# The head of a cross-attention sublayer: from two blocks and one loop to one block with three engines sharing the weights, keys and values

## The chip, the cores and the metric

The kernel runs on one core of one Trainium2 chip. The metric is the device time of one execution in microseconds; the kernel before takes 3425.08 us, the median of three runs (3424.62 to 3426.75). One execution was taken by the profiler as well.

## What is computed

A decoder of four layers works on eight sequences of 256 tokens by 256 features, each layer with attention, cross-attention and a feed-forward part, twelve sublayers in all. The change touches one of them, the cross-attention of layer 1, called L1X. Its context has 64 tokens per sequence. Queries and output go through an int8 rounding by row, on the activations and on the weights:

```
def _qdq(x):
    s = max(max(abs(x), axis=-1) / 127.0, 1e-8)
    return clip(round(x / s), -127.0, 127.0) * s

q = _qdq(x) @ _qdq(wq).T + bq          # [B, 256, 256]
kv = cond @ wkv.T + bkv                # cond: [B, 64, 256]
k, v = split(kv)                       # 16 heads of 16 columns each
attn = softmax(q k^T / sqrt(16))       # over the 64 context tokens
out = _qdq(attn v) @ _qdq(wp).T + bp   # then x = layernorm(x + out)
```

The weights wq and wp must be rounded and turned (transposed) once; keys and values of all eight sequences must be made once; the rest is done for each sequence.

## The kernel before, in words

The five engines run queues of their own, in an order written out by hand, and wait for each other on semaphores. A `nc.Block()` ends with all engines meeting; `S.clear()` is a block of its own on GpSimd (POOL) that sets the sublayer's semaphores to zero. SyncE (SP) only issues the load of the next sublayer's weights, at the start of the first block of a sublayer.

`sublayer_l1_cross` has three blocks, with a clear between them.

The first is the head. VectorE rounds wq and wp (`quantize_rows`, L1911 to L1917), writes the mask columns of `Vall` (L1994), adds the bias to the keys (L1998), and for each of eight sequences adds the bias to the values (L2003) and writes them in two interleaved halves with a scale of 0 or 1 per partition (L2005), so that one 128 by 34 block holds a pair of heads and two columns for the softmax sums. It then scales the first x (`row_scales`, L1923 to L1925). TensorE makes the keys of all sequences (512 columns), then the values of eight sequences into banks 2 to 5, then turns the rounded weights (L2030), then the first rounded x, then the first queries. ScalarE copies the turned weights (L2041), rounds x by way of int16 (`act_xq`, L1930 and L1933) and copies x and the queries (L216, L1969). POOL lays each sequence's context out twice (L2050).

The second block has POOL alone: `pool_keys_values` writes `kd`, the keys of one sequence spread by a head mask (two products of 512 columns, L1974), and copies that sequence's values to `Vd` (L1976).

The third is the loop of slots. A slot u is one half of the tokens and one half of the heads of a sequence, so four slots (U) are one sequence. TensorE issues in slot u: scores u+1 (L2069), the turn of the probabilities u-1 (L2078), the values u-2 (L2090); in the first slot of a sequence also the turn of the next x and the output projection of two sequences ago, in the second the next queries, in the fourth the turn of the outputs. VectorE takes the maximum and subtracts it (L2161, L2164), forms outputs in slot 1 (L2175, L2176) with their scales (L1923 to L1925, into `oscale`), the residual and its statistics in slot 2 (L2185), the scales of an x in slot 3, and the normalised result (L282) in slot 0. ScalarE does the exponential (L2136), the copy of turned probabilities (L2129) and the roundings. POOL makes the next sequence's `kd` and `Vd` once `scores_made` and `o_made` say that all four slots of the last sequence are done, then the residual's bias `Xb` (L2214), then the inverse root for the norm (`pool_rstd`, L331).

The lines named L1912, L1913 are the scale and its inverse of a weight; L347 is the helper `project` (matrix products over two halves of the features); L178 is the start of a block.

Of the kernel before, what the change touches and what calls it, by code (L numbers as in the profile page):

```python
# [15 lines left out]
P = 128  # L16
SEQS = 8
TOK = 256
TT = TOK // P
DM = 256  # L20
# [1845 lines left out]
def sublayer_l1_cross(core, n, prefetch):  # L1866
# [13 lines left out]
    with Sublayer(core, n) as S:  # L1880
        w = S.w
        tmp = S.sb("tmp", [P, TT, DM])
# [3 lines left out]
        kT = S.sb("kT", [P, KC, SEQS + 1, CTX])  # L1886
        Vall = S.sb("Vall", [P, SEQS + 1, PAIRS, VW])
        kd = S.sb("kd", [P, 2, KC, HC, CTX])
        Vd = S.sb("Vd", [P, 2, PAIRS, VW])
# [12 lines left out]
        (w_ready, w_turned, w_taken, ctx_ready, kv_made, xq_ready, q_made, q_ready, kd_ready, vd_ready, scores_made, diff_ready,  # L1902
         exp_ready, turned, turned_ready, o_made, o_read, x_scaled, x_rounded, o_scaled, o_rounded, xb_ready, bqs_ready) = S.sem(
            "w_ready", "w_turned", "w_taken", "ctx_ready", "kv_made", "xq_ready", "q_made", "q_ready", "kd_ready", "vd_ready",
            "scores_made", "diff_ready", "exp_ready", "turned", "turned_ready", "o_made", "o_read", "x_scaled", "x_rounded", "o_scaled",
            "o_rounded", "xb_ready", "bqs_ready")

        def quantize_rows(v, out, x, sem):

            e = v.eng  # L1910
            v(e.tensor_reduce(am[:], x, AX.X, ALU.max, apply_absolute_value=True))  # L1911
            v(e.tensor_scalar(sc[:], am[:], 1.0 / 127.0, 1e-8, ALU.mult, ALU.max))  # L1912
            v(e.reciprocal(inv[:], sc[:]))  # L1913
            for k in range(TT):
                v(e.tensor_scalar(tmp[:, k, :], x[:, k, :], inv[:, k:k + 1], MAGIC, ALU.mult, ALU.add), free=k == 0)
            for k in range(TT):
                v(e.tensor_scalar(out[:, k, :], tmp[:, k, :], MAGIC, sc[:, k:k + 1], ALU.subtract, ALU.mult), sem, free=k == 0)  # L1917

# [60 lines left out]
        rows = [w["wq"][:, t:t + 1, :] for t in range(KC)] + [w["wp"][:, t:t + 1, :] for t in range(KC)]  # L1979
        with nc.Block() as block:  # L1980
            @block.sync
            def _(sp):
                prefetch(sp)

            @block.vector
            def _(eng):
                v = Counted(eng, S.vec_step)
                eng.wait_ge(S.loaded, 16)
                quantize_rows(v, w["wq"], w["wq"], w_ready)
                quantize_rows(v, w["wp"], w["wp"], w_ready)  # L1990
                v(eng.memset(kT[:, :, SEQS, :], 0.0), free=True)
                v(eng.memset(Vall[:, SEQS], 0.0), free=True)
                for u in range(2):
                    v(eng.tensor_scalar(Vall[:, 0:SEQS, :, 2 * DH + u], c.ones[:, 0:SEQS * PAIRS].rearrange("p (s g) -> p s g", s=SEQS),  # L1994
                                        w["um"][:, u:u + 1], None, ALU.mult), free=True)
                eng.wait_ge(kv_made, 1)
                for ch in range(KC):
                    v(eng.tensor_scalar(kT[:, ch, 0:SEQS, :], c.bank(ch).rearrange("p (s m) -> p s m", s=SEQS),  # L1998
                                        w["bk"][:, ch:ch + 1], None, ALU.add))
                for s_ in range(SEQS):  # L2000
                    eng.wait_ge(kv_made, 2 + s_ // 2)
                    t_ = tmp[:, s_ % 2, :]
                    v(eng.tensor_tensor(t_, c.bank(2 + s_ // 2)[:, (s_ % 2) * DM:(s_ % 2 + 1) * DM], w["bv"], ALU.add))  # L2003
                    for u in range(2):
                        v(eng.tensor_scalar(Vall[:, s_, :, u * DH:(u + 1) * DH],  # L2005
                                            t_.rearrange("p (g u d) -> p g u d", u=2, d=DH)[:, :, u, :], w["um"][:, u:u + 1], None,
                                            ALU.mult))
                v(eng.memset(c.On[:], 0.0))
                v(eng.tensor_scalar(bqs[:], w["bq"], DH ** -0.5, None, ALU.mult), bqs_ready, free=True)
                row_scales(v, xs, c.X[:, TT:2 * TT, :], x_scaled)  # L2010

            @block.tensor
            def _(pe):
                pe.wait_ge(S.loaded, 16)
                for ch in range(KC):
                    last = project(pe, c.bank(ch), lambda k: w["wk"][:, k, ch * P:(ch + 1) * P],
                                   lambda k: c.k["cT"][:, k].rearrange("p s m -> p (s m)"))
                last.then_inc(kv_made, 1)
                pe.wait_ge(ctx_ready, 2)
                for s_ in range(SEQS):  # L2020
                    last = project(pe, c.bank(2 + s_ // 2)[:, (s_ % 2) * DM:(s_ % 2 + 1) * DM],
                                   lambda k: ctx2[:, k, s_].rearrange("p r m -> p (r m)"), lambda k: w["wv"][:, k, :])
                    if s_ % 2:
                        last.then_inc(kv_made, 1)
                pe.wait_ge(w_ready, 4)
                for t, row in enumerate(rows):
                    if t >= 2:
                        pe.wait_ge(w_taken, t - 1)
                    for k in range(KC):
                        last = pe.transpose(c.bank(6 + t % 2)[:, k * P:(k + 1) * P], row[:, 0, k * P:(k + 1) * P], c.k["ident"])  # L2030
                    last.then_inc(w_turned, 1)
                pe_turn_xq(pe)
                pe.wait_ge(w_taken, KC)
                pe_q(pe)

            @block.scalar
            def _(a):
                for t in range(len(rows)):
                    a.wait_ge(w_turned, t + 1)
                    out = (wqT if t < KC else wpT)[:, :, (t % KC) * P:(t % KC + 1) * P]  # L2040
                    a.copy(out, c.bank(6 + t % 2)[:, 0:KC * P].rearrange("p (k t) -> p k t", k=KC)).then_inc(w_taken, 1)  # L2041
                act_xq(a, 0, 0)
                S.act_xT(a)
                a.wait_ge(bqs_ready, 1)
                act_q(a, 0)

            @block.gpsimd
            def _(g):
                for u in range(2):
                    g.tensor_copy(ctx2[:, :, :, u, :], c.k["cT"]).then_inc(ctx_ready, 1)  # L2050
        S.clear()
        with nc.Block() as block:
            @block.gpsimd
            def _(g):
                pool_keys_values(g, 0, 0)
        S.clear()

        with nc.Block() as block:
            @block.tensor
            def _(pe):  # L2060
                def scores(u):

                    b, j, ch = u // U, u // KC % TT, u % KC
                    if b and u % U == 0:
                        pe.wait_ge(q_ready, KC * b)
                        pe.wait_ge(kd_ready, b)
# [14 lines left out]
                def values(u):  # L2081
# [3 lines left out]
                    if b and u % U == 0:  # L2085
                        pe.wait_ge(vd_ready, b)
                        pe.wait_ge(o_read, b)
                    for g in range(4):
                        q = 4 * ch + g
                        last = pe.matmul(c.bank(1 + j)[:, q * VW:(q + 1) * VW], pT[:, u % 2, g * P:(g + 1) * P],  # L2090
                                         Vd[:, b % 2, q, :], start=True, stop=True)
                    last.then_inc(o_made, 1)

                def turn_outputs(i):
                    pe.wait_ge(S.on_ready, TT * (i + 1))
                    if i:
                        pe.wait_ge(S.oT_ready, i)
                    S.pe_turn_on(pe, 6)
# [5 lines left out]

                scores(0)
                for u in range((NS + 2) * U):
# [7 lines left out]
                    if r == 0 and b + 1 < NS:  # L2114
                        pe_turn_xq(pe, b)
                    if r == 0 and b >= 2:
                        project_outputs(b - 2)
                    if r == 1 and b + 1 < NS:
                        pe_q(pe, b)
# [4 lines left out]
            def _(a):  # L2124
# [6 lines left out]
                act_xq(a, 1, 0)  # L2131
                for u in range((NS + 2) * U):
# [6 lines left out]
                    if r == 0 and b + 1 < NS:  # L2139
                        if b:  # L2140
                            a.wait_ge(q_made, b)
                        S.act_xT(a, t=b)
                    if r == 1 and b + 1 < NS:
                        act_q(a, (b + 1) % 2, b)
                    if r == 2 and 1 <= b <= NS:
                        act_on(a, b - 1)
                    if r == 3 and b + 2 < NS:
                        act_xq(a, b + 2, b + 1)
# [6 lines left out]
            def _(eng):  # L2155
# [31 lines left out]

                row_scales(v, xs, c.X[:, 2 * TT:3 * TT, :], x_scaled)
                for u in range((NS + 2) * U + 1):
# [9 lines left out]
                    if r == 3 and b + 2 < NS:  # L2199
                        eng.wait_ge(xq_ready, TT * (b + 1))  # L2200
# [3 lines left out]
            def _(g):  # L2204
                for b in range(NS + 2):
# [1382 lines left out]
```

## Time and profile before

| | before |
|---|---|
| median of three runs | 3425.08 us |
| lowest, highest | 3424.62, 3426.75 us |
| the profiled execution | 3418.61 us |
| its span, first to last instruction | 3416.5 us |
| mean granted TensorE clock | 0.898 of full speed |
| L1X's three blocks in the trace | 1378.4 to about 1544.5 us |

All times in the rows below are microseconds from the start of the span. In a timeline row stand the start, the length, the engine (PE is TensorE, PEld its weight loads, DVE is VectorE, ACT is ScalarE), the line, the operation, what it writes and reads, the shape, and how often it follows directly; in square brackets how long the engine had been idle and what released it. A float32 product by TensorE shows as two records.

### The profile page before, as it was taken

Reading aid. Unit: us, or ns where it says so; the run is one execution under the profiler, and the core shown is the slowest. Engines: PE = TensorE matmul, PEld = TensorE weight load, DVE = VectorE, ACT = ScalarE, POOL = GpSimd, SP = SyncE. Lnnn points to the kernel's source line nnn. Section 1 sums busy time; section 2 is a strip of 40 time slices with the busy share of each in tenths; the row PEclk is TensorE's granted clock in tenths of the full one; section 3 lists DMA queues with packets and bytes.
Section 4 is the critical chain, followed back from the end, with each engine's and each line's share of the span. In section 5 each row is a group of like instructions: output and inputs, shape, how many; then the busy total and the mean of one; then the engine's idle time right before and its main releaser. Section 6 shows DMA issues by size and latency. Waiting matters only on the chain. (4 is left out here: it accounts for less than half of the span.)

```text
span 3416.5 us, 55647 instructions
## 1 busy us (share of the span) xinstructions
PE 2930.2 (86%) x17032; PEld 2161.2 (63%) x17052; DVE 2467.6 (72%) x7691; ACT 1911.0 (56%) x5781; POOL 588.1 (17%) x976
## 2 busy tenths in 40 slices
PE   8986775969999999784589866699999999999676
PEld 5763443847777778561257653477777777778454
DVE  5666775468888888667956587667767767767698
ACT  4656884236556555356622246566666666666343
POOL 0004441111111111121112113211111111111100
PEclk9996666989999999896589998899999999999688
DMA  1005775000000000101100104100000000000012
GB/s 66 2 1 102 134 128 154 1 16 1 1 1 1 1 1 1 47 1 51 31 22 1 52 14 141 28 1 1 1 1 1 1 1 1 1 1 1 38 28 47
DMA packets 192550, 96.29 MB, mean 28 GB/s; under 512 B 186240, under 2 KB 190464, under 8 KB 190592
## 3 DMA queue, kind: packets, MB, share of 16 engines
q1 hardware_dynamic: 192256, 92.73, 11.2%
q8 instruction: 141, 2.31, 0.3%
q14 instruction: 153, 1.25, 0.1%
HBM read 44.47 MB, written 2.10 MB: 14 GB/s over the span
## 5 line engine op out<-in xcount | busy, mean ns | idle before, releaser
L347 PE MATMUL ps<-s_weights_b,s_XT 128*128 128x512 f32 (+1 forms) x640 | 296.1, 592 | 11.4 <-ACT L1A_qn L2379 5.1
L2444 POOL TENSOR_TENSOR L3A_rstd<-L3A_ve,s_mhalf 128x4 f32<-128x4 f32 x144 | 145.1, 1008 | 820.0 <-DVE L3A_ve L2404 820.0
L2521 ACT ACTIVATE L3A_probs<-L3A_masked,L3A_negmax 128x128 f32<-128x128 f32 (+1 forms) x512 | 233.1, 467 | 89.9 <-DVE L3A_negmax L2572 89.9
L2491 PE MATMUL ps<-s_weights_b,L3A_OT 128*128 128x256 f32 x1024 | 263.2, 380 | 0.0
L2572 DVE CUSTOM_DVE_ANT_0 L3A_masked<-ps,L3A_hidden,L3A_negrstd 128x128 f32<-128x128 f32 (+1 forms) x512 | 192.5, 414 | 86.2 <-PE ps L2463 75.2
L347 PE MATMUL ps<-s_weights_b,s_Xc 128*128 128x512 f32 x512 | 240.9, 593 | 0.0
L2369 ACT ACTIVATE s_oT<-ps 128x128 bf16<-128x128 f32 x576 | 151.7, 278 | 140.8 <-PE ps L347 140.0
L2428 DVE TENSOR_TENSOR L3A_rot<-ps,L3A_G 128x512 f32<-128x512 f32 x144 | 99.6, 692 | 174.7 <-ACT s_oT L2369 129.0
L918 ACT ACTIVATE L0X_pf<-ps,L0X_bias,L0X_qscale 128x512 int16<-128x512 f32 x256 | 196.4, 783 | 30.9 <-POOL L0X_bias L836 28.1
L950 DVE TENSOR_REDUCE L0X_negmax<-ps 128x2 f32<-128x1024 f32 x128 | 155.2, 1223 | 64.2 <-PE ps L862 62.1
L2491 PEld LDWEIGHTS ps<-s_weights_b,L3A_OT 128*128 128x128 f32 x1024 | 175.3, 191 | 13.2
L347 PEld LDWEIGHTS ps<-s_weights_b,s_XT 128*128 128x128 f32 x640 | 121.3, 208 | 92.9 <-issue 73.0
L2444 POOL TENSOR_TENSOR L1A_rstd<-L1A_var,s_mhalf 128x4 f32<-128x4 f32 x80 | 85.4, 1067 | 540.3 <-DVE L1A_var L2399 540.3
L331 POOL TENSOR_TENSOR s_rs<-s_ve,s_mhalf 128x2 f32<-128x2 f32 x73 | 60.5, 828 | 551.9 <-DVE s_ve L275 539.1
L2463 PE MATMUL ps<-L3A_kT,L3A_qT 128*128 128x256 f32 x512 | 153.0, 381 | 0.0
L2480 PE MATMUL ps<-L3A_probsT,L3A_V 128*128 128x256 f32 x512 | 152.6, 380 | 0.0
L2379 ACT ACTIVATE L1A_qn<-ps,L1A_nmr,L1A_rstd 128x128 f32<-128x128 f32 x320 | 121.0, 464 | 39.3 <-DVE L1A_nmr L2412 37.9
L2529 ACT COPY L3A_probsT<-ps 128x384 f32<-128x384 f32 x256 | 122.8, 480 | 35.5 <-PE ps L365 35.5
L2480 PEld LDWEIGHTS ps<-L3A_probsT,L3A_V 128*128 128x128 f32 x512 | 89.2, 191 | 71.8 <-issue 71.7
L2491 PE MATMUL ps<-s_weights_b,L1A_OT 128*128 128x256 f32 x512 | 131.3, 380 | 0.0
L347 PEld LDWEIGHTS ps<-s_weights_b,s_Xc 128*128 128x128 f32 x512 | 87.4, 191 | 61.1 <-issue 61.1
L862 PE MATMUL ps<-L0X_kT,L0X_qT 64*128 64x512 bf16 x256 | 70.1, 546 | 61.7 <-ACT L0X_pf L918 61.6
(541 smaller groups left out, 8254.7 us busy)
## 6 DMA issues: line engine op xcount, KB each, us to landing
s_weights_b<-w_L3A SPq DMA_DIRECT2D x1, 9984.0 KB, 26.6
s_weights_b<-w_L1A SPq DMA_DIRECT2D x1, 7936.0 KB, 21.2
s_weights_a<-w_L2F SPq DMA_DIRECT2D x1, 4226.0 KB, 13.3
s_weights_b<-w_L1F SPq DMA_DIRECT2D x1, 3840.0 KB, 12.5
s_weights_b<-w_L3F SPq DMA_DIRECT2D x1, 3136.0 KB, 10.2
s_weights_a<-w_L2A SPq DMA_DIRECT2D x1, 2898.0 KB, 9.6
s_weights_a<-w_L0F SPq DMA_DIRECT2D x1, 2176.0 KB, 8.6
L0X_pT<-L0X_pf SPq DMA_TRANSPOSE x128, 3.2
```

What stands on the lines that cost most here:

```text
L347: last = pe.matmul(out, lhs(k), rhs(k), start=(k == 0), stop=(k == n - 1))
L918: last = a.activation(pf[:, p % 4, x, :], c.bank(2 * (p % 3) + x), ACT.Exp, scale=qs[:, b % 2, at:at + 1], bias=nms[:, p % 4, x:x + 1], ac ...
L950: v(eng.tensor_reduce(nmx[:, p % 4, :], c.ps[:, 2 * (p % 3):2 * (p % 3) + 2, :], AX.X, ALU.max, negate=True), max_ready, free=True)
L2369: last = a.activation(squares[:, j, s * P:(s + 1) * P], c.bank(j)[:, s * P:(s + 1) * P], ACT.Square, accum_out=var[:, j, s:s + 1])
L2379: last = a.activation(qn[:, j, s * P:(s + 1) * P], c.bank(j)[:, s * P:(s + 1) * P], ACT.Identity, scale=rstd[:, j, 4 * slot(g) + s:4 * slo ...
L2444: p.tensor_tensor(rstd[:, j, 4 * slot(g):4 * slot(g) + 4], src[:, j, :], c.mhalf[:, 0:4], ALU.pow).then_inc(pow_ready, 1)
L2463: pe.matmul(bank[:, P:3 * P], qT[:, g % 2, s, P:TOK], kT[:, i % 2, h // REP, :], start=True, stop=True).then_inc(scores_made, 1)
L2480: pe.matmul(c.bank(7)[:, 0:TOK], V[:, i % 2, 0, d], prT[:, u % 2, 0:TOK], start=True, stop=False)
L2491: last = pe.matmul(c.bank(3)[:, j * DM:(j + 1) * DM], OT[:, u % 4, j * P:(j + 1) * P], w["wo"][:, h, :], start=(h == 0 and j == 0), stop=( ...
L2521: last = a.activation(pr[:, u % 4, cols], ms[:, u % 2, cols], ACT.Exp, bias=nmx[:, h, j:j + 1], scale=-1.0, accum_out=sm[:, h, j:j + 1])
L2529: a.copy(prT[:, u % 2, :], c.bank(6)[:, 0:3 * P]).then_inc(probsT_ready, 1)
L2572: last = eng.tensor_tensor_reduce(out=ms[:, u % 2, cols], in0=s[:, cols], in1=hidden[:, P - j * P:2 * P], scale=-1.0 if gated else nrs[:, ...
```

## The change

One block takes the place of three, and the clears between them go. The queues are in the order below.

- wq and wp: VectorE makes only the scales (`vec_weight_scales`); ScalarE rounds by way of int16 (`act_weights`), as it does x. wp is rounded in slot 2 of the loop, turned by TensorE in slot 3 and copied by ScalarE in slot 4, each behind what the slot already issues.
- Keys: ScalarE adds the bias while it evicts them (Identity, two of 512 columns).
- Values: VectorE adds the bias to a bank of two sequences at a time (512 columns) into two buffers that lie idle (`c.R`, `Ob`); ScalarE writes the two halves of two sequences (256 columns each) with the 0 or 1 scale.
- TensorE's order in the head: keys, turns of wq, values of pairs 0 and 1, turn of x 0, values of pair 2, queries 0, values of pair 3, first scores.
- The rounding of x 1 by ScalarE moves ahead of the values; POOL makes the keys of sequences 0 and 1 as soon as `kT` is written.
- `Vd` goes: the value products read `Vall` in place. For the keys of sequence b+1 POOL waits until the scores of sequence b-1 are made (`scores_made`), and no more for its values (`o_made`).
- Memsets of unused rows and of `c.On` go. The counts of the loop's waits grow by one, since nothing is cleared ahead of it.

```diff
-        def pool_keys_values(g, b, at):
+        def pool_keys(g, b, at):
             for ch in range(KC):
                 last = g.tensor_tensor(kd[:, b, ch], over(kT[:, ch, at, :], HC), spread(w["hm"], CTX), ALU.mult)
             last.then_inc(kd_ready, 1)
-            g.tensor_copy(Vd[:, b].rearrange("p g c -> p (g c)"), Vall[:, at].rearrange("p g c -> p (g c)")).then_inc(vd_ready, 1)
+        def vec_weight_scales(v, m):
+            e = v.eng
+            v(e.tensor_reduce(am[:], weights[m], AX.X, ALU.max, apply_absolute_value=True))
+            v(e.tensor_scalar(ws[:, m, 0, :], am[:], 1.0 / 127.0, 1e-8, ALU.mult, ALU.max))
+            v(e.reciprocal(ws[:, m, 1, :], ws[:, m, 0, :]), w_scaled, free=True)
+        def act_weights(a, m):
+            a.wait_ge(w_scaled, m + 1)
+            if m:
+                a.wait_ge(w_ready, KC)
+            for k in range(KC):
+                a.activation(wn[:, k, :], weights[m][:, k, :], ACT.Copy, scale=ws[:, m, 1, k:k + 1]).then_inc(w_rounded, 1)
+            for k in range(KC):
+                a.wait_ge(w_rounded, KC * m + k + 1)
+                a.activation(weights[m][:, k, :], wn[:, k, :], ACT.Copy, scale=ws[:, m, 0, k:k + 1]).then_inc(w_ready, 1)
+        def vec_bias_values(v, pair):
+            v.eng.wait_ge(kv_made, 2 + pair)
+            if pair >= 2:
+                v.eng.wait_ge(V_ready, pair - 1)
+            v(v.eng.tensor_tensor(biased(pair), c.bank(2 + pair).rearrange("p (s d) -> p s d", s=2), over(w["bv"], 2), ALU.add),
+              v_biased, free=True)
+        def act_take_values(a, pair):
+            a.wait_ge(v_biased, pair + 1)
+            for u in range(2):
+                src = biased(pair).rearrange("p s (g u d) -> p s g u d", u=2, d=DH)[:, :, :, u, :]
+                last = a.activation(Vall[:, 2 * pair:2 * pair + 2, :, u * DH:(u + 1) * DH], src, ACT.Copy,
+                                    scale=w["um"][:, u:u + 1])
+            last.then_inc(V_ready, 1)
...
+                def scores(u):
+                    if u >= 2:
+                        pe.wait_ge(diff_ready, u - 1)
+                    else:
+                        pe.wait_ge(V_ready, 3 + u)
+                        pe.wait_ge(kd_ready, 1)
+                        pe.wait_ge(q_ready, KC)
...
+                pe_turn_weights(pe, 0)
+                pe_values(pe, 0)
+                pe_values(pe, 1)
+                pe.wait_ge(kT_ready, KC)
                 pe_turn_xq(pe)
+                pe_values(pe, 2)
                 pe.wait_ge(w_taken, KC)
                 pe_q(pe)
+                pe_values(pe, 3)
                 scores(0)
...
+                act_weights(a, 0)
+                a.wait_ge(kv_made, 1)
+                for ch in range(KC):
+                    a.activation(kT[:, ch].rearrange("p s m -> p (s m)"), c.bank(ch), ACT.Identity,
+                                 bias=w["bk"][:, ch:ch + 1]).then_inc(kT_ready, 1)
+                act_xq(a, 0, 0)
+                act_take_weights(a, 0)
+                S.act_xT(a)
+                act_xq(a, 1, 1)
+                act_take_values(a, 0)
+                act_take_values(a, 1)
+                a.wait_ge(bqs_ready, 1)
+                act_q(a, 0)
+                act_take_values(a, 2)
+                act_take_values(a, 3)
...
             @block.gpsimd
             def _(g):
+                for u in range(2):
+                    g.tensor_copy(ctx2[:, :, :, u, :], c.k["cT"]).then_inc(ctx_ready, 1)
+                g.wait_ge(kT_ready, KC)
+                pool_keys(g, 0, 0)
                 for b in range(NS + 2):
                     if b + 1 < NS:
                         if b:
                             g.wait_ge(scores_made, U * b)
-                            g.wait_ge(o_made, U * b)
-                        pool_keys_values(g, (b + 1) % 2, b + 1)
+                        pool_keys(g, (b + 1) % 2, b + 1)
```

## Rows read from the trace of the kernel before

**Rows 1.** The page's first part: busy us, share of the span, instructions.

```profile
PE 2930.2 (86%) x17032; PEld 2161.2 (63%) x17052; DVE 2467.6 (72%) x7691; ACT 1911.0 (56%) x5781; POOL 588.1 (17%) x976
```

**Rows 2.** Stretches: length, busy time of PE, PEld, DVE, ACT, POOL, clock, DMA.

```profile
1378.40:1409.30 30.90, 18.55 (x60) 12.47 (x61) 16.81 (x49) 4.43 (x11) 4.41 (x5) 0.72 0.32 128
...
1404.50:1409.30 4.80, 0.00 (x0) 0.00 (x1) 0.00 (x0) 0.70 (x2) 2.39 (x3) 0.50 0.00 0
...
1439.80:1454.90 15.10, 14.30 (x81) 10.58 (x81) 11.48 (x26) 9.33 (x20) 4.33 (x5) 1.00 0.01 2
...
1750.00:1800.00 50.00, 50.00 (x426) 38.16 (x426) 30.71 (x92) 12.07 (x24) 10.85 (x12) 0.99 0.00 1
```

**Rows 3.** Timeline of the head and its blocks, all engines, in order of time.

```profile
1378.44 2.02 POOL L2050 COPY L1X_ctx<-s_const 128x1024 f32<-128x1024 f32 x2 [1.97 <-POOLq L178]
...
1378.45 5.62 PE L347 MATMUL ps<-s_const,s_weights_a 128*128 128x512 f32 x8 [5.05 <-PEq L178]
1379.17 0.32 DVE L1912 TENSOR_SCALAR L1X_sc<-L1X_am 128x2 f32<-128x2 f32 x1
...
1379.53 0.17 DVE L1913 RECIPROCAL L1X_inv<-L1X_sc 128x2 f32<-128x2 f32 x1
...
1383.91 7.07 PE L347 MATMUL ps<-s_weights_a,L1X_ctx 128*128 128x256 f32 x32
...
1391.24 0.65 ACT L2041 COPY L1X_wqT<-ps 128x256 f32<-128x256 f32 x2 [22.08 <-PE ps L2030]
...
1394.37 0.61 DVE L2005 TENSOR_SCALAR L1X_Vall<-L1X_tmp,s_weights_a 128x128 f32<-128x128 f32 x2
...
1396.86 0.91 ACT L1930 ACTIVATE L1X_xn<-s_X,L1X_xscale 128x256 int16<-128x256 f32 x2 [4.07 <-DVE L1X_xscale L1925]
1397.67 0.89 ACT L1933 ACTIVATE L1X_Xq<-L1X_xn,L1X_xscale 128x256 f32<-128x256 int16 x2
...
1399.77 0.59 ACT L216 COPY s_XT<-ps 128x512 f32<-128x512 f32 x1 [1.21 <-PE ps L1956]
...
1400.50 3.75 PE L347 MATMUL ps<-s_XT,L1X_wqT 128*128 128x256 f32 x8 [0.77 <-ACT s_XT L216]
1404.36 0.84 ACT L1969 ACTIVATE L1X_qT<-ps,L1X_bqs 128x256 f32<-128x256 f32 x2 [4.00 <-PE ps L347]
1406.04 2.04 POOL L1974 TENSOR_TENSOR L1X_kd<-L1X_kT,s_weights_a 128x512 f32<-128x512 f32 x2 [25.58 <-DVEq L2052]
...
1409.33 3.75 PE L2069 MATMUL ps<-L1X_kd,L1X_qT 128*128 128x512 f32 x4 [5.07 <-PEq L178]
```

**Rows 4.** Timeline of the first two sequences' slots, rows chosen for their durations.

```profile
1412.14 0.69 DVE L2164 TENSOR_TENSOR L1X_pr<-ps,L1X_mx 128x512 f32<-128x512 f32 x1
...
1416.46 1.02 PE L2069 MATMUL ps<-L1X_kd,L1X_qT 128*128 128x512 f32 x2
...
1422.94 0.63 PE L1956 MATMUL ps<-s_const,L1X_Xq 128*128 128x128 f32 x4
...
1425.53 1.97 PE L347 MATMUL ps<-s_XT,L1X_wqT 128*128 128x256 f32 x8
...
1427.83 0.41 POOL L1976 COPY L1X_Vd<-L1X_Vall 128x272 f32<-128x272 f32 x1
1427.95 0.31 DVE L1924 TENSOR_SCALAR L1X_oscale<-L1X_am 128x2 f32<-128x2 f32 x1
```

**Rows 5.** Timeline of sequence 2, from the inverse root to the outputs.

```profile
1446.06 0.71 POOL L331 TENSOR_TENSOR s_rs<-s_ve,s_mhalf 128x2 f32<-128x2 f32 x1 [2.54 <-DVE s_ve L275]
...
1448.06 0.17 DVE L1924 TENSOR_SCALAR L1X_xscale<-L1X_am 128x2 f32<-128x2 f32 x1
...
1448.47 0.91 ACT L1930 ACTIVATE L1X_xn<-s_X,L1X_xscale 128x256 int16<-128x256 f32 x2
...
1450.23 0.42 PEld L1956 LDWEIGHTS ps<-s_const,L1X_Xq 128*128 128x128 f32 x4 [0.18 <-ACT L1X_Xq L1933]
...
1454.90 0.26 DVE L2175 RECIPROCAL L1X_ri<-ps 128x16 f32<-128x16 f32 x1 [2.94 <-PE ps L2090]
```

More of the change, by code:

```diff
@@ L1881, in sublayer_l1_cross @@
         w = S.w
[L1882 removed]
+        wn = S.sb("wn", [P, KC, DM], I16)
+        ws = S.sb("wscale", [P, 2, 2, KC])
         wqT = S.sb("wqT", [P, KC, DM])
@@ L1901, in sublayer_l1_cross @@
         ri = S.sb("ri", [P, PAIRS, 2])
[L1902 removed]
+        (w_ready, w_turned, w_taken, ctx_ready, kv_made, kT_ready, V_ready, w_scaled, w_rounded, masks_ready, v_biased, xq_ready, q_made, q_ready, kd_ready, scores_made, diff_ready,
          exp_ready, turned, turned_ready, o_made, o_read, x_scaled, x_rounded, o_scaled, o_rounded, xb_ready, bqs_ready) = S.sem(
[L1904 removed]
+            "w_ready", "w_turned", "w_taken", "ctx_ready", "kv_made", "kT_ready", "V_ready", "w_scaled", "w_rounded", "masks_ready", "v_biased",
+            "xq_ready", "q_made", "q_ready", "kd_ready",
             "scores_made", "diff_ready", "exp_ready", "turned", "turned_ready", "o_made", "o_read", "x_scaled", "x_rounded", "o_scaled",
             "o_rounded", "xb_ready", "bqs_ready")
[L1908 to L1917, printed above, removed]
         def row_scales(v, out, x, sem):
@@ L1975, in pool_keys_values @@
             last.then_inc(kd_ready, 1)
-            g.tensor_copy(Vd[:, b].rearrange("p g c -> p (g c)"), Vall[:, at].rearrange("p g c -> p (g c)")).then_inc(vd_ready, 1)
-        rows = [w["wq"][:, t:t + 1, :] for t in range(KC)] + [w["wp"][:, t:t + 1, :] for t in range(KC)]
+        weights = [w["wq"], w["wp"]]
+        def vec_weight_scales(v, m):
[3 more added lines that the diff above has]
+            v(e.reciprocal(ws[:, m, 1, :], ws[:, m, 0, :]), w_scaled, free=True)
@@ new lines, in act_weights, with pe_turn_weights @@
+        def act_weights(a, m):
[7 more added lines that the diff above has]
+                a.activation(weights[m][:, k, :], wn[:, k, :], ACT.Copy, scale=ws[:, m, 0, k:k + 1]).then_inc(w_ready, 1)
+        def pe_turn_weights(pe, m):
+            for t in range(KC):
+                pe.wait_ge(w_ready, KC * m + t + 1)
+                if m:
+                    pe.wait_ge(w_taken, t + 1)
+                for k in range(KC):
+                    last = pe.transpose(c.bank(6 + t)[:, k * P:(k + 1) * P], weights[m][:, t, k * P:(k + 1) * P], c.k["ident"])
+                last.then_inc(w_turned, 1)
@@ new lines, in pe_values, with act_take_weights @@
+        def pe_values(pe, pair):
+            for s_ in (2 * pair, 2 * pair + 1):
+                last = project(pe, c.bank(2 + pair)[:, (s_ % 2) * DM:(s_ % 2 + 1) * DM],
+                               lambda k: ctx2[:, k, s_].rearrange("p r m -> p (r m)"), lambda k: w["wv"][:, k, :])
+            last.then_inc(kv_made, 1)
+        def act_take_weights(a, m):
+            for t in range(KC):
+                a.wait_ge(w_turned, KC * m + t + 1)
+                a.copy((wqT, wpT)[m][:, :, t * P:(t + 1) * P],
+                       c.bank(6 + t)[:, 0:KC * P].rearrange("p (k t) -> p k t", k=KC)).then_inc(w_taken, 1)
@@ new lines, in biased @@
+        def biased(pair):
+            return (c.R, Ob)[pair % 2][:]
+        def vec_bias_values(v, pair):
[6 more added lines that the diff above has]
+            a.wait_ge(v_biased, pair + 1)
+            if pair == 0:
+                a.wait_ge(masks_ready, 1)
+            for u in range(2):
[3 more added lines that the diff above has]
+            last.then_inc(V_ready, 1)
@@ L1983, in _ @@
                 prefetch(sp)
[L1985 to L2058, printed above, removed]
             @block.tensor
@@ L2090, in values @@
                         last = pe.matmul(c.bank(1 + j)[:, q * VW:(q + 1) * VW], pT[:, u % 2, g * P:(g + 1) * P],
-                                         Vd[:, b % 2, q, :], start=True, stop=True)
+                                         Vall[:, b, q, :], start=True, stop=True)
                     last.then_inc(o_made, 1)
@@ L2097, in turn_outputs @@
                         pe.wait_ge(S.oT_ready, i)
+                    else:
+                        pe.wait_ge(w_taken, 2 * KC)
                     S.pe_turn_on(pe, 6)
@@ L2103, in project_outputs @@
                     S.pe_project_on(pe, wpT, 7, i)
+                pe.wait_ge(S.loaded, 16)
+                for ch in range(KC):
+                    last = project(pe, c.bank(ch), lambda k: w["wk"][:, k, ch * P:(ch + 1) * P],
+                                   lambda k: c.k["cT"][:, k].rearrange("p s m -> p (s m)"))
+                last.then_inc(kv_made, 1)
+                pe.wait_ge(ctx_ready, 2)
+                pe_turn_weights(pe, 0)
+                pe_values(pe, 0)
+                pe_values(pe, 1)
+                pe.wait_ge(kT_ready, KC)
+                pe_turn_xq(pe)
+                pe_values(pe, 2)
+                pe.wait_ge(w_taken, KC)
+                pe_q(pe)
+                pe_values(pe, 3)
                 scores(0)
@@ L2129, in take @@
                     a.copy(pT[:, u % 2, :], c.bank(3)).then_inc(turned_ready, 1)
-                act_xq(a, 1, 0)
+                act_weights(a, 0)
+                a.wait_ge(kv_made, 1)
+                for ch in range(KC):
+                    a.activation(kT[:, ch].rearrange("p s m -> p (s m)"), c.bank(ch), ACT.Identity,
[10 more added lines that the diff above has]
+                act_take_values(a, 3)
                 for u in range((NS + 2) * U):
@@ L2186, in residual @@
                     S.vec_norm_stats(v)
+                eng.wait_ge(S.loaded, 16)
+                vec_weight_scales(v, 0)
+                row_scales(v, xs, c.X[:, TT:2 * TT, :], x_scaled)
+                vec_weight_scales(v, 1)
+                v(eng.tensor_scalar(bqs[:], w["bq"], DH ** -0.5, None, ALU.mult), bqs_ready, free=True)
+                for u in range(2):
+                    v(eng.tensor_scalar(Vall[:, :, :, 2 * DH + u], c.ones[:, 0:SEQS * PAIRS].rearrange("p (s g) -> p s g", s=SEQS),
+                                        w["um"][:, u:u + 1], None, ALU.mult), masks_ready if u else None)
+                vec_bias_values(v, 0)
+                eng.wait_ge(xq_ready, TT)
                 row_scales(v, xs, c.X[:, 2 * TT:3 * TT, :], x_scaled)
+                for pair in range(1, SEQS // 2):
+                    vec_bias_values(v, pair)
                 for u in range((NS + 2) * U + 1):
@@ L2204, in _ @@
             def _(g):
+                for u in range(2):
+                    g.tensor_copy(ctx2[:, :, :, u, :], c.k["cT"]).then_inc(ctx_ready, 1)
+                g.wait_ge(kT_ready, KC)
+                pool_keys(g, 0, 0)
                 for b in range(NS + 2):
```

31 lines of the change are left out of this document (17 added, 14 removed).

## The prediction, made before the changed kernel was run

> **What bounds the kernel now.** I read the busy times first: TensorE works 86% of the span, more than any other engine, but that is a mean over twelve sublayers [rows 1]. The stretches by window say where L1X stands. From 1378.40 to 1409.30 us (the head: two blocks, and the empty time between them) TensorE is busy 18.55 of 30.90 us with a granted clock of 0.72; in one sequence of the slot loop (1439.80 to 1454.90) it is busy 14.30 of 15.10 at 1.00 [rows 2]. So the loop is bound by TensorE's in-order queue and the head is not. The timeline of the head shows what ends last there. TensorE has done the last values at 1390.98, but VectorE, which rounds both weights, biases the keys and writes the values alone, ends them only at 1394.98; then come its scales of x, ScalarE's rounding (1396.86 to 1398.56), a turn, a copy, the queries at half clock (3.75 us) and ScalarE's copy to 1405.20 [rows 3]. Then the block changes: 0.84 us empty, POOL's keys and values alone (1406.04 to 1408.43), 0.88 us empty, and the first two scores at 1409.33, again at half clock: 3.75 us for four records where two take 1.02 later [rows 3, 4]. The clock row of 1404.50 to 1409.30 is 0.50 with TensorE idle; it is the lower of the two levels, 1.2 of 2.4 GHz [rows 2].
>
> **The new head, step by step.** All engines start at 1378.45 as before. POOL's two context copies and VectorE's first reduction, scale and reciprocal are unchanged, so the scales of wq are there at 1379.70 [rows 3]. I replay the queues in before's time.
> TensorE: keys until 1383.9 (cold at first, as now). The rounded wq is ready at 1381.43: two pairs of ScalarE work as for x (0.91, the second pair 0.81 after the first, 0.89). The turns of wq take 0.45 of TensorE, one record to the next (0.63 with its latency in [rows 4]): 1384.35. A pair of sequences' values is eight of the 32 records of 7.07 us, 1.77: pairs 0 and 1 until 1387.9. Turn of x 0.45: 1388.35. Pair 2: 1390.1. Queries at full clock 1.8 (1.97 with latency, [rows 4]): 1391.9. Pair 3: 1393.7, visible at 1393.85.
> ScalarE: two key evictions of 512 columns, 0.59 each as the copy of x [rows 3], 1384.1 to 1385.3; x rounded by 1386.9; wq taken by 1387.5; copy of x at 1388.5; x of sequence 1 rounded by 1390.7; values of pairs 0 and 1 until 1392.3; queries to 1393.1; values of pair 2 to 1394.0.
> The last link is pair 3: VectorE adds the bias to a whole bank, 0.69 for 512 elements from PSUM [rows 4], 1393.9 to 1394.6; ScalarE writes it in two, 0.9, to 1395.5; the second scores wait for that, and the first were issued at about 1394.1. POOL's kd is made at 1385.3 to 1389.4, far ahead.
> The unknown is ScalarE's strided write of 256 elements. Below: the 256 element copy, 0.65 a pair; above: one microsecond each, which is over the 0.84 of a whole pair of queries; I take 0.45, the row it is nearest to being the 0.91 pair of the same engine, operand kind and size [rows 3]. At the lower bound the head gains 0.2 us, at the upper it loses 3.9 (five of them in series behind 1390.7, then two behind the last bias).
> Into the loop: first scores are evicted from 1395.2, second scores end at 1396.6; turn of x 1 until 1396.85, scores 2, turn 0, and queries 1 from 1398.3 to 1400.1, all at full clock since TensorE had no rest over 0.6 us since 1383.9. Scores 3 start at 1400.1; before it is 1416.46 [rows 4]. **The head gives 16.4 us**. Of this about 4 is clock (3.75 against 1.97, and 3.75 against some 1.9), 1.7 the two empty stretches, 2.4 POOL's stage, and the rest VectorE's chain and ScalarE's rounding, now side by side.
>
> **What the slots pay.** The output weights come back as four ScalarE rounds (1.7 us) in slot 2, two TensorE turns in slot 3 and two copies (0.65) in slot 4. In slots 3 to 5 TensorE's queue has no idle time that a row puts above 0.1 us, so the turn goes in whole: 0.45. ScalarE's 1.7 delays exp of slot 3 from 1418.96 to 1420.24 and the rounding of x 2 to 1423.0; TensorE asks for these at 1422.15 and (after its own 0.45) 1423.4, from 1422.94 [rows 4], so they hide. The copies push exp of slot 5 by 0.65 (1.2 with the rest), and TensorE wants it 2 us later. Cost 0.45; if the cover were gone 1.7 more.
>
> **Values read in place, keys released earlier.** Vd's copy is off POOL; it costs TensorE nothing to read Vall (same 34 columns). But two rows show what else POOL does. VectorE's 128x2 TENSOR_SCALAR takes 0.17 normally and 0.31 at 1427.95, ending at 1428.26, just as POOL's Vd copy (1427.83, 0.41) ends; and 0.32 at 1379.17, ending at 1379.49 where the first of POOL's two copies ends [rows 3, 4]. It is held until POOL's instruction is over, and let in between two of POOL's. Without Vd the scale of the outputs is 0.14 shorter, on the path (outputs, scale, next differences): six sequences had it, the last two had none; I take 0.75 for them.
> On the other side, from sequence 2 POOL no longer waits for the values of the sequence (o_made): its keys follow right behind its rstd, since scores_made is long there. rstd ends at 1446.77 [rows 5]; two products of 1.02 (2.04 the pair, [rows 3]) last until 1448.81, and VectorE's scale of x at 1448.06 (0.17) falls into the second: it ends at 1448.81 instead of 1448.23, **0.58 late**. ScalarE starts its rounding at 1448.47, just behind, so it is late by the same, and TensorE was already idle 0.18 us for it at 1450.23, then goes back to back until the outputs at 1454.90 [rows 5]: nothing absorbs it. That repeats where POOL makes keys after an rstd and x is still scaled: sequences 2 to 5, 4 x 0.58 = 2.3 us lost. Bounds of one: 0 (if the phase moves by a microsecond) and 1.85 (below).
> The Trainium skill, "SBUF — State Buffer", section "SBUF: two separate sides", has VectorE in its two-port modes and GpSimd take one port pair as an exclusive lock, for a whole instruction. Rows above show the hold; the page doesn't say who gets the pair between two queued POOL operations. By the rows' release the loss is 2.3; if the queue kept it, the second rival below.
>
> **Sum.** 16.4 - 0.45 + 0.75 - 2.3 = 14.4 us. Nothing behind L1X hangs on the clock on the wall: its weights were prefetched at the head's start and the next block begins when L1X ends. The profiled execution took 3418.6 us, so 3404.2 in it; the median of the runs is 3425.08, 6.5 higher, the difference lying around the profiled one, and I take the same 14.4 off it: 3410.7.
>
> **Rivals.**
> A, ScalarE becomes the head's bound: strided writes near 1 us, 3.9 lost, 10.5 us gained: 3414.6. For: it has some 10 us of work between 1384.1 and 1395.5 and no long gap; against: the row of the same size is 0.91 for two [rows 3].
> B, POOL keeps the port through keys and the residual's bias. It then holds VectorE's scale from 1448.06 to 1450.1 (kd, kd, and 1.27 of Xb, which now follows the keys), 1.85 late in four sequences, 7.4 instead of 2.3: gain 9.3, 3415.8. Against: two rows show the scale let in at the boundary.
> C, the heads don't overlap as ordered, as a wait placed badly (values of pair 3 before the first scores, or x 1's rounding ahead of the values) makes the queues take turns: half of the 16.4 goes, gain 6, 3419. Within what no change could be told from.
> D, slower: the clock. TensorE now runs from 1378 on without the cold stretch of 1398 to 1413. If the granted clock then fell to 1.2 GHz in the loop, each sequence would pay 1.8 for queries (3.75 against 1.97), as much for the output projection, 3.5 for four scores, and about 5.5 for turns and values: 12.6 us. It decides from 1.15 sequences on, and two such sequences give 3436. Against: the window 1750.00 to 1800.00 has TensorE busy all 50 us at 0.99 [rows 2].
> E, it is hidden anyway: TensorE idles from 1405 to 1409 and DMA is not waited for, so no cover exists; small.
>
> **How the numbers follow.** Forecast 0.62 (gain 12 to 17), A 0.10, B 0.10, C 0.10, D 0.04, E and unnamed 0.04. Runs of this kernel can't tell a change under 0.2%, 6.9 us, from none, so faster means below 3418.2. Forecast, A and B lie below, and a third of C: 0.86. Same: the rest of C and most of E, 0.10. Slower: D, 0.04. The range takes the best case (lower bound of writes, no hold on the scale: 17 gained, plus 3 us of scatter between executions) and the far side of A, B and half of C: 3405 to 3418.5.
>
> **What would show it.** Right: first scores 14 to 16 us after the block's start and one block where there were two; queries in 1.97 us; scores 3 some 21.7 us after the start (38.0 now); a sequence without and with held scale as 15.0 and 15.6 us, the TENSOR_SCALAR of x at 0.7 us in four of them; POOL's keys right behind rstd. Wrong: writes of values over 0.6 us each (A), a scale of 2 us (B), first scores later than 20 us after the start (C), a clock under 1.00 in the loop (D). The forecast as a whole falls if L1X shortens by less than 10 us or by more than 18.

## The result and the profile after

The changed kernel takes 3409.34 us (median of five, 3408.41 to 3412.57) against 3425.03 (median of five, 3422.19 to 3426.75) before: ratio 0.9957, 95% interval 0.9945 to 0.9968, so between 11 and 19 us faster. The forecast was 3410.7. The two profiled executions lie nearer to each other, 3418.61 and 3408.41, 10.2 us; where the 4.2 us between this and the forecast of 14.4 are is told below.

L1X runs from the issue of L1F's weight load to that of L2A's: 1378.41 to 1545.53 before, 1378.16 to 1530.88 after, 167.12 and 152.72 us. That is 14.40 us, the sum of the forecast. Two stretches of the kernel after, the head until the first scores and one sequence with a norm, answer to [rows 2] (the columns are the same):

```profile
1378.16:1393.53 15.37, 15.10 (x57) 10.62 (x57) 7.32 (x19) 10.40 (x25) 6.07 (x6) 0.87 0.65 257
1438.59:1454.15 15.56, 14.32 (x81) 10.59 (x81) 11.94 (x26) 9.43 (x20) 3.95 (x4) 1.00 0.01 2
```

TensorE is now busy 15.10 of 15.37 us of the head, where it was 18.55 of 30.90; the sequence got longer, 15.56 for 15.11 to 15.12. The timeline of the head after, in order of time, answers to [rows 3]:

```profile
1378.93 0.32 DVE L1973 TENSOR_SCALAR L1X_wscale<-L1X_am 128x2 f32<-128x2 f32 x1
...
1379.49 0.91 ACT L1982 ACTIVATE L1X_wn<-s_weights_a,L1X_wscale 128x256 int16<-128x256 f32 x2 [10.58 <-DVE L1X_wscale L1974]
...
1383.84 1.27 ACT L2134 ACTIVATE L1X_kT<-ps,s_weights_a 128x512 f32<-128x512 f32 x2 [2.64 <-PE ps L347]
...
1387.44 0.81 DVE L1913 TENSOR_SCALAR L1X_xscale<-L1X_am 128x2 f32<-128x2 f32 x1
...
1389.69 1.89 PE L347 MATMUL ps<-s_XT,L1X_wqT 128*128 128x256 f32 x8
...
1393.35 0.69 DVE L2018 TENSOR_TENSOR L1X_Ob<-ps,s_weights_a 128x512 f32<-128x512 f32 x1 [1.39 <-PE ps L347]
1393.53 0.30 PEld L2051 LDWEIGHTS ps<-L1X_kd,L1X_qT 128*128 128x128 f32 x2 [0.62 <-ACT L1X_Vall L2028]
1393.53 1.13 PE L2051 MATMUL ps<-L1X_kd,L1X_qT 128*128 128x512 f32 x2 [0.22 <-ACT L1X_Vall L2028]
1394.07 0.91 ACT L2028 ACTIVATE L1X_Vall<-L1X_Ob,s_weights_a 128x256 f32<-128x256 f32 x2 [0.60 <-DVE L1X_Ob L2018]
...
1395.03 1.12 PE L2051 MATMUL ps<-L1X_kd,L1X_qT 128*128 128x512 f32 x2 [0.38 <-ACT L1X_Vall L2028]
...
1399.46 1.02 PE L2051 MATMUL ps<-L1X_kd,L1X_qT 128*128 128x512 f32 x2
```

The strided writes of values take 0.91 the pair, the value taken. The queries run in 1.89 us where they took 3.75. The first scores wait for ScalarE and stand 15.4 us behind the start (30.9 before). Scores 3, the point where the forecast closed the head, stand at 1399.46 - 1378.16 = 21.3 for 38.0: a gain of 16.7. What POOL and VectorE do in sequence 2 of the kernel after answers to [rows 5]:

```profile
1429.17 0.71 POOL L331 TENSOR_TENSOR s_rs<-s_ve,s_mhalf 128x2 f32<-128x2 f32 x1 [14.07 <-DVE s_ve L275]
1429.85 2.05 POOL L1963 TENSOR_TENSOR L1X_kd<-L1X_kT,s_weights_a 128x512 f32<-128x512 f32 x2
...
1431.17 0.75 DVE L1913 TENSOR_SCALAR L1X_xscale<-L1X_am 128x2 f32<-128x2 f32 x1
...
1431.86 1.27 POOL L2246 TENSOR_TENSOR s_Xc<-s_X,s_weights_a 128x512 f32<-128x512 f32 x1
```

The keys follow the inverse root without a gap, and VectorE's scale of two numbers, 0.17 us of work, ends with them. Four sequences have it. In the table, L1X from its start to the first instruction of each sequence's outputs, with the gain so far:

| outputs of sequence | 0 | 1 | 2 | 3 | 4 | 5 | 6 | 7 |
|---|---|---|---|---|---|---|---|---|
| before | 47.32 | 61.37 | 76.49 | 91.61 | 106.72 | 121.83 | 136.15 | 151.92 |
| after | 30.96 | 44.87 | 60.43 | 75.99 | 91.55 | 107.10 | 121.29 | 137.61 |
| gain | 16.36 | 16.50 | 16.06 | 15.62 | 15.17 | 14.73 | 14.86 | 14.31 |

16.7 less 0.4 in the first slots; 0.14 back in a sequence without keys behind the root; 0.44 lost in each of four (0.58 less 0.14); and 0.55 in the last, which was not forecast. TensorE's clock is at the lower of its two levels for the last projection but one in both (3.62 us before, 3.76 after, where 1.97 is usual in the loop), and comes back up later in the kernel after: the last values take 1.43 us there for 0.98. These two differences make 0.59.

### The profile page after: what moved, and what is told of

The parts are those of the page before. It is cut to its first block and busy times, and to the rows that moved or that the text cites. A ratio compares the mean times of both kernels' runs of the same rounds, so it can differ in the third digit from the quotient of the medians.

```text
span 3406.6 us, 55599 instructions
## 1 busy us (share of the span) xinstructions
PE 2934.4 (86%) x17052; PEld 2161.3 (63%) x17052; DVE 2459.8 (72%) x7658; ACT 1919.3 (56%) x5799; POOL 586.5 (17%) x968
## 5 line engine op out<-in xcount | busy, mean ns | idle before, releaser
L918 ACT ACTIVATE L0X_pf<-ps,L0X_bias,L0X_qscale 128x512 int16<-128x512 f32 x256 | 196.4, 783 | 30.9 <-POOL L0X_bias L836 28.8
```

What stands on the lines that cost most here:

```text
L918: last = a.activation(pf[:, p % 4, x, :], c.bank(2 * (p % 3) + x), ACT.Exp, scale=qs[:, b % 2, at:at + 1], bias=nms[:, p % 4, x:x + 1], ac ...
```

## The experiments

There are eight. "After once more" and "with wp in the head" were executed five times each, the others once, so what is compared is the length of L1X, read as above; the time of every profiled execution stands in the last table of the next section. Each kernel is given as its edit.

**Before once more.** No edit.

> The kernel before, unchanged, profiled a second time. Measure: the length of L1X from its first instruction to the first of L1F (167.1 us before, 152.7 after), and the start of L3A's first inverse root against the trace's own end. Theory (what lies between the 14.4 us that L1X lost and the 10.2 us between the two profiled executions is TensorE's clock in a later stretch): L1X is 167.1 +- 0.3 again, while the span differs from 3416.5 by 2 to 8 us, all of it where the granted clock is at its lower level for longer. Rival (executions differ everywhere by a little): L1X differs as much as any stretch of its length.

L1X 167.12 again, to the hundredth; execution 3420.69. Later stretches repeat the first profile here (L2A 222.5, L3A 963.8; the 2 us are ahead of L1X, which starts at 1380.46 instead of 1378.41). Within the first 26 us of the kernel the second and third group of projections take 2.94 and 3.78 us here and 1.97 and 1.99 in the first profile, so TensorE ran them at the lower level for longer, as the theory has it. L1X of this kernel repeats, but this pair alone could not show where the rest of the difference between before and after comes from.

**POOL's keys behind the second differences.**

```diff
                             g.wait_ge(scores_made, U * b)
+                            g.wait_ge(diff_ready, U * b + 2)
```

> The changed kernel, with one wait more on POOL: the keys of sequence b+1 start only when the second differences of sequence b are done, so that keys and Xb lie beside VectorE's wait for TensorE. Theory (POOL's keys hold VectorE's scale of x in four sequences): that scale falls from 0.75 to 0.17 us in all of them, the sequences with a norm go from 15.56 to 14.98 us, L1X from 152.7 to 150.4. Rival (the longer sequence comes from TensorE reading Vall in place, or from the lost o_made wait in another way): sequences stay at 15.56, L1X at 152.7.

L1X 150.01, sequences of 14.98 to 14.99, all scales of x and of outputs at 0.17. Timeline of sequences 3 and 4 of this kernel:

```profile
1446.03 0.71 POOL L331 TENSOR_TENSOR s_rs<-s_ve,s_mhalf 128x2 f32<-128x2 f32 x1 [5.67 <-DVE s_ve L275]
1448.02 0.17 DVE L1913 TENSOR_SCALAR L1X_xscale<-L1X_am 128x2 f32<-128x2 f32 x1
...
1452.07 2.04 POOL L1963 TENSOR_TENSOR L1X_kd<-L1X_kT,s_weights_a 128x512 f32<-128x512 f32 x2 [5.34 <-DVE L1X_pr L2181]
1454.08 1.26 POOL L2247 TENSOR_TENSOR s_Xc<-s_X,s_weights_a 128x512 f32<-128x512 f32 x1
1454.87 0.26 DVE L2192 RECIPROCAL L1X_ri<-ps 128x16 f32<-128x16 f32 x1 [2.94 <-PE ps L2071]
```

The same POOL work, moved by 5 us, now lies beside the 2.94 us for which VectorE waits and beside its first outputs, which read PSUM and are not longer for it (0.26 us); it costs nothing. The 0.58 per sequence was the hold: at the outputs of sequence 6 it stands at 119.01 for 121.29, 2.28 = 4 x 0.57. The other 0.4 of the 2.7 us lie behind that, where the last values take 0.98 us again and not 1.43.

**The wait for the values back, without the copy.**

```diff
                             g.wait_ge(scores_made, U * b)
+                            g.wait_ge(o_made, U * b)
```

> The changed kernel, with the wait for o_made put back on POOL ahead of the keys, and no copy of values. Theory (a POOL operation holds VectorE's scale when it is under way): keys end just before VectorE's scale of the outputs, and Xb, now directly behind them where the copy of values stood, holds that scale for about 1.2 us in sequences 2 to 6, while the scale of x is free again: 5 x 1.04 - 2.3, L1X 155.6. Rival (only products with the head mask hold, or the port goes to VectorE first): the scale of outputs stays at 0.17, L1X 150.4.

L1X 155.97. Timeline of one sequence:

```profile
1443.22 2.04 POOL L1963 TENSOR_TENSOR L1X_kd<-L1X_kT,s_weights_a 128x512 f32<-128x512 f32 x2 [8.24 <-PE ps L2071]
...
1445.22 1.27 POOL L2247 TENSOR_TENSOR s_Xc<-s_X,s_weights_a 128x512 f32<-128x512 f32 x1
1445.33 1.18 DVE L1913 TENSOR_SCALAR L1X_oscale<-L1X_am 128x2 f32<-128x2 f32 x1
```

Xb starts 0.11 us ahead of the scale, and the scale lasts until Xb ends: 1.17 or 1.18 in five sequences, four of them 15.98 us long and the one without a scale of x 15.21. Dropping a 0.41 us copy while keeping its wait would have made the slots slower, 15.98 for 15.12 before. It also shows that the hold is not tied to one POOL operation.

**Vd, its copy and its waits back.**

```diff
             last.then_inc(kd_ready, 1)
+            if at < 2:
+                g.wait_ge(V_ready, SEQS // 2)
+            g.tensor_copy(Vd[:, b].rearrange("p g c -> p (g c)"), Vall[:, at].rearrange("p g c -> p (g c)")).then_inc(vd_ready, 1)
...
                             g.wait_ge(scores_made, U * b)
+                            g.wait_ge(o_made, U * b)
...
-                                         Vall[:, b, q, :], start=True, stop=True)
+                                         Vd[:, b % 2, q, :], start=True, stop=True)
```

> The changed kernel, with Vd, its copy on POOL and the o_made wait back, as in the loop before: the head alone is new. Theory: scale of x free (2.3 back), scale of the outputs at 0.31 in six sequences (0.8 lost), sequences with a norm at 15.11, L1X 151.2; the head's gain stays whole. Rival (reading Vall in place is itself worth time on TensorE): L1X over 152.7.

L1X 150.50, sequences of 15.11 to 15.12, scales of outputs at 0.30 to 0.32. Some of the 2.2 us are the last sequence's clock; at the outputs of sequence 6, ahead of it, this kernel stands at 119.84 and the changed one at 121.29, 1.45 apart for 1.5 forecast. So "values read in place", with the keys released as the change releases them, is a loss of 1.5 us: the head alone is the whole gain. The value products take the same time from either place, 0.98 us for eight records. The single execution of this kernel took 3397.90 us, the shortest of all, 10.5 less than the first profile of the changed one. Only 2.2 of that is L1X; L2A is 4.5 and L3A 3.3 shorter, for reasons that are open (below).

**After once more, and with wp in the head.** The second is the gate above and:

```diff
                 act_weights(a, 0)
+                act_weights(a, 1)
...
                 scores(0)
+                pe_turn_weights(pe, 1)
...
-                    if u == 3:
-                        pe_turn_weights(pe, 1)
...
                     if u == 2:
-                        act_weights(a, 1)
-                    if u == U:
                         act_take_weights(a, 1)
```

> The changed kernel again, unchanged, beside the next one on the same chip. Theory (the gain is L1X's alone; what else differs between executions is how long TensorE runs at the lower clock at the heads of L2A and L3A): L1X 152.7 +- 0.2; the stretch from L2A's load to L2X's 218.7 or 222.8 and L3A 963.8 or 967.6, whichever, without regard to L1X; median 15.5 +- 3 below before. Rival (the new L1X moves the later stretches for good): both later stretches as in the first profile, 223.0 and 967.6.

> The changed kernel with POOL's keys behind the second differences, and wp rounded by ScalarE right behind wq in the head, where it sat idle 2.6 us before the keys; its turns by TensorE between the first and the second scores, where it sat idle 0.4 us, its copies in slot 2. Theory: 0.4 us of slots 3 to 5 come back and nothing is lost in the head, L1X 149.6 against 150.0 with the gate alone; time 18.5 us below before. Rival (wp's turns between the scores push the head's chain, as these two follow each other on the path): first outputs as late as with wp in the slots, L1X 150.0 or above.

L1X 152.92 and 149.57. The turns of wp went into TensorE's wait for the last values, as this timeline of the second kernel shows, and the second scores came 1.51 us behind the first, 1.50 without them:

```profile
1394.83 1.12 PE L2051 MATMUL ps<-L1X_kd,L1X_qT 128*128 128x512 f32 x2 [0.21 <-ACT L1X_Vall L2028]
1395.38 0.91 ACT L2028 ACTIVATE L1X_Vall<-L1X_Ob,s_weights_a 128x256 f32<-128x256 f32 x2 [0.60 <-DVE L1X_Ob L2018]
1395.79 0.60 PE L1994 MATMUL ps<-s_const,s_weights_a 128*128 128x128 f32 x4
...
1396.34 1.13 PE L2051 MATMUL ps<-L1X_kd,L1X_qT 128*128 128x512 f32 x2
```

First outputs at 30.62 against 30.93 with the gate alone, 0.3 of the 0.4; outputs of sequence 6 at 118.61 against 119.01, the 0.4. (The two profiles of the changed kernel lie 0.14 apart at the first outputs, 30.96 and 31.10.) Of the unchanged kernel, L1X and L3A (964.23) came as the theory had them; the rival fell on L3A, while L2A (223.12) fits both. The times: after 3406.80 (3405.03 to 3407.50), this one 3405.07 (3402.69 to 3405.99), before on the same chip 3424.24; ratios to before 0.9947 (0.9935 to 0.9960) and 0.9944 (0.9930 to 0.9957). This is the lowest median, 19 us below before, but its distance from the changed kernel, 1.7 us, is less than the intervals tell; only the traces show the 3.3 us of L1X.

**A block boundary ahead of the loop.**

```diff
                 pe_values(pe, 3)
+        with nc.Block() as block:
...
                 scores(0)
```

> The changed kernel with the block cut in two ahead of the loop, so that all engines meet once after the head; no clear, the same queues and order otherwise. Theory: the first scores wait for ScalarE's last values (16.8 us after the start) and 0.85 us of meeting, 17.7 instead of 15.3; the second scores follow them rather than the last values, so the loop is 2.2 us later, L1X 154.9, clock at 1.00. Rival (the rest of TensorE drops it to the lower level): queries of sequence 1 in 3.7 us instead of 1.9, L1X 157 to 159.

The queues of all engines are cut at this place; the edit shows TensorE's. L1X 156.22, 3.3 above the 152.92 of the changed kernel on the same chip; the outputs of sequence 0 come at 33.94 instead of 31.10. Neither number was right. TensorE rests 2.13 us and then runs the first scores at the lower clock (the granted clock is 0.55 from 1396.83 to 1400.24), but gets the upper back before the queries, which take 1.89 us:

```profile
1396.83 3.41 PE L2111 MATMUL ps<-L1X_kd,L1X_qT 128*128 128x512 f32 x4 [2.13 <-PEq L2033]
1400.04 0.88 PE L1945 MATMUL ps<-s_const,L1X_Xq 128*128 128x128 f32 x4
1400.75 1.02 PE L2111 MATMUL ps<-L1X_kd,L1X_qT 128*128 128x512 f32 x2
```

Of the change's gain, one boundary is thus worth 2.8 us at the first outputs: the meeting, the overlap and some clock, which this run does not separate.

**The values' part alone, on the kernel before.**

```diff
-                for s_ in range(SEQS):
-                    eng.wait_ge(kv_made, 2 + s_ // 2)
-                    t_ = tmp[:, s_ % 2, :]
-                    v(eng.tensor_tensor(t_, ...))
-                    for u in range(2):
-                        v(eng.tensor_scalar(Vall[:, s_, :, u * DH:(u + 1) * DH], ...))
+                for pair in range(SEQS // 2):
+                    eng.wait_ge(kv_made, 2 + pair)
+                    if pair >= 2:
+                        eng.wait_ge(V_ready, pair - 1)
+                    v(eng.tensor_tensor((c.R, Ob)[pair % 2][:], c.bank(2 + pair).rearrange("p (s d) -> p s d", s=2),
+                                        over(w["bv"], 2), ALU.add), v_biased, free=True)
...
             def _(a):
+                for pair in range(SEQS // 2):
+                    a.wait_ge(v_biased, pair + 1)
+                    for u in range(2):
...
+                        last = a.activation(Vall[:, 2 * pair:2 * pair + 2, :, u * DH:(u + 1) * DH], src, ACT.Copy,
+                                            scale=w["um"][:, u:u + 1])
+                    last.then_inc(V_ready, 1)
```

> The kernel before with one part of the change: the bias of the values by VectorE on a bank of two sequences and the two halves written by ScalarE; three blocks, weights on VectorE, Vd as before. Theory (VectorE's chain of values was what the scales of x waited for): the last bias ends 0.7 us behind TensorE's last values instead of 4.0, x is scaled 3.1 to 3.4 us earlier, first scores as much: L1X 164.0 with the queries still at the lower clock; if TensorE's shorter rest lets it keep the upper one, 161.5. Rival (the empty stretches and POOL's stage set the head, or ScalarE, now with values ahead of the turned weights, is late): L1X 166 to 167.

L1X 164.48: 2.6 of the head's 16.7. VectorE scaled x 2.7 us earlier and the first scores came 3.0 earlier, but the queries still took 3.41 and the first scores 3.75 for four records. Who writes the values was a small part of what the head lost. No run took the weights alone off VectorE or left out both boundaries alone, so of the other 14 us only the 2.8 of one boundary has a run of its own; how the rest divides is read from the rows.

## Why the prediction was right

- **What bounds the head.** Right. The chain named (values on VectorE, scales, rounding, turn, queries at half clock, two boundaries, POOL alone) went, and 16.7 us came for 16.4. The closing link, pair 3 through VectorE and ScalarE before the second scores, was the one that held: of TensorE's two waits at the head's end, 0.22 is for ScalarE's write of pair 2, ahead of the first scores, and 0.38 for that of pair 3, ahead of the second.
- **ScalarE's unknown write.** 0.91 the pair as taken; rival A (near 1 us each) fell. Its price counts five writes in series behind 1390.7, where the order has six (pairs 0 to 2, two each).
- **Slots.** 0.45 forecast. From scores 3 (16.7) to the first outputs (16.36) it is 0.3 to 0.4, and moving the work gave 0.3 to 0.4.
- **Vd and the hold.** 0.58 in each of four, forecast and measured (0.75 for 0.17), and 0.14 back in the others. The two experiments with a wait more on POOL took the hold away and moved it to another instruction at will, which is more than the first trace could show. Rival B (POOL's queue keeps the port) fell: VectorE comes in between the keys and Xb, as between the keys in the head, where the scale at 1387.44 lasts 0.81, until the third of POOL's four products ends (4.05 us for the four from 1385.18).
- **Rivals C, D and E.** The queues overlapped in the order forecast; the granted clock was 1.00 from the first scores (1393.53) to 1438.00 and in the sequence behind it; and L1X shortened by all of the 14.4, so nothing hid it.
- **The exact 14.4.** The mechanism was right, the equality to a tenth was luck. The head gave 0.3 more than forecast, the slots cost 0.1 less, and the shorter scale of the outputs gave 0.84 (six times 0.14) for the 0.75 taken; the last sequence, at nothing in the sum, took 0.55 of that back.
- **What was not forecast.** The sum said that nothing behind L1X changes, so the profile should have shown 3404.2; it showed 3408.4. L1X gave its 14.4, and what lies behind it took 4.7 back in that execution, 3.8 of it in L3A (an earlier start of L1X and a shorter time outside the span gave 0.5 again, which makes the 10.2). L2A and L3A, the attention sublayers of layers 2 and 3, vary by 4 to 5 us each over the ten profiles, mostly between two lengths and not together, and the start of L1X by 8. (L2A is measured from the issue of L2X's weight load to that of L2F's, L3A from its first inverse root to its last.)

| | L1X | start of L1X | L2A, load to load | L3A, first to last root | execution |
|---|---|---|---|---|---|
| before | 167.12 | 1378.41 | 222.52 | 963.78 | 3418.61 |
| before again | 167.12 | 1380.46 | 222.54 | 963.77 | 3420.69 |
| after | 152.72 | 1378.16 | 223.02 | 967.57 | 3408.41 |
| after again | 152.92 | 1380.68 | 223.12 | 964.23 | 3407.50 |
| gate on differences | 150.01 | 1380.04 | 218.92 | 967.68 | 3403.98 |
| gate on values | 155.97 | 1382.18 | 223.41 | 964.23 | 3412.51 |
| Vd back | 150.50 | 1377.70 | 218.48 | 964.25 | 3397.90 |
| both | 149.57 | 1379.42 | 221.81 | 964.28 | 3402.69 |
| two blocks | 156.22 | 1379.50 | 223.19 | 966.24 | 3413.77 |
| values alone | 164.48 | 1373.92 | 221.16 | 966.72 | 3412.22 |

("Both" is the gate on differences with wp in the head.) Two kernels were profiled twice. L3A differs by 3.3 us between the two executions of the changed kernel, and the start of L1X by 2.1 and 2.5; L2A repeats to 0.1 in both pairs. So the two lengths of L3A come with the execution, while for L2A it is open whether its short form goes with a kernel or with an execution: the kernels that had it (218.48 and 218.92) were profiled once each. There the granted clock is 0.83 to 0.84 and 0.91 in the first two 20 us of L2A, where it is 0.76 and 0.71 to 0.73 in the two kernels profiled twice.

The head of L3A in the changed kernel's first profile shows how. These are stretches of before (first fence) and after (second), at the same place in the work, with TensorE's clock in the third column from the right:

```profile
2180.00:2190.00 10.00, 7.02 (x28) 4.25 (x27) 4.43 (x10) 4.90 (x21) 2.01 (x2) 0.94 0.00 1
...
2200.00:2220.50 20.50, 19.02 (x97) 13.56 (x96) 17.13 (x64) 15.21 (x70) 4.13 (x5) 1.00 0.00 0
```

```profile
2166.00:2176.00 10.00, 6.66 (x23) 3.74 (x22) 4.43 (x10) 3.93 (x20) 2.02 (x2) 0.84 0.00 1
...
2186.00:2206.50 20.50, 17.88 (x77) 11.47 (x78) 15.47 (x60) 13.75 (x66) 3.11 (x5) 0.92 0.00 1
```

Before, the granted clock is 0.94 and then 1.00; after, it is 0.84 and 0.92 for the same work, and projections of 1.88 us took 2.76 and 3.57. By the 45th microsecond of L3A 3.8 us are gone, and from there to its end the two run in step to 0.02. That L1X decides which length a later stretch takes is not shown: the changed kernel alone had both of L3A's.

So the last 1 to 3 us between the forecast and the medians (gains of 15.7 and 17.4 in two sets of runs for 14.4 in L1X) stay open. Both intervals hold 14.4, and L3A alone differs by more between two executions of one kernel.

## What to carry to other kernels

Where several engines take turns in a head that runs once, put their queues in one block and replay them, engine by engine, with durations from the trace: this forecast 16.4 us here, and 16.7 came. Whenever a GpSimd instruction moves, even to be dropped or released earlier, look which small VectorE instruction now starts beside it: seven copies of 0.4 us saved here cost 1.5 in sum, and one more wait made a gain of 0.8 of it (119.01 for 119.84 at the outputs of sequence 6). Judge a change of ten microseconds by the length of its stage in the trace, since a stage that it never touched differed by 3.3 between two executions of the same kernel.

## What was not expected of the hardware

With a rest of TensorE of 2.13 us ahead of the loop, the first scores ran at the lower of its two levels (3.41 us for four records, against 1.12 to 1.13 for two), while with rests of 0.22 and 0.38 us the granted clock stayed at 1.00. And the length of L1X repeated to 0.00 us between two executions of the kernel before and to 0.20 between two of the changed one, while L3A differed by 3.3 us between the latter.
